# A GRU with a quantised MLP and experts: w_hh loaded on SyncE's queue, quantisation moved by two slots

## The diff under test

The load of w_hh is issued by SyncE, as the fifth transfer of its queue, behind the first group of x, both halves of w_ih and cond, and ahead of the rest of x; ScalarE's queue keeps the two bias loads. All numbers of the quantisation's slots grow by two, so it runs in slots 2 to 36 in place of 0 to 34.

```diff
-Q_ABS, Q_SUM, Q_RED, Q_CLIP, Q_INV, Q_DIV, Q_TERN = 0, 12, 13, 14, 15, 16, 17
+Q_ABS, Q_SUM, Q_RED, Q_CLIP, Q_INV, Q_DIV, Q_TERN = 2, 14, 15, 16, 17, 18, 19
 QUANT = range(Q_TERN + 18)
...
             e.dma_start(cond[:, :, :], condT).then_inc(S["ld_bias"], 16)
+            e.dma_start(whf[:, :, :], w_hh).then_inc(S["ld_whh"], 16)
             e.dma_start(xf[:, :, GROUP:1024], xT[:, :, GROUP:1024]).then_inc(S["ld_x"], 16)
...
         def _(e):
-            e.dma_start(whf[:, :, :], w_hh).then_inc(S["ld_whh"], 16)
             e.dma_start(bias[:, 0, :], b_ih).then_inc(S["ld_bias"], 16)
```

## The program it belongs to

```python
# GRU cell, 256 times one after the other
gi = x @ W_ih + b_ih            # needs no h: projected ahead
gh = h @ W_hh + b_hh
r, z = sigmoid(i_r + h_r), sigmoid(i_z + h_z)
n = tanh(i_n + r * h_n)
h = (1 - z) * n + z * h
# ternary weights of the MLP behind it
scale = 1 / clip(mean(abs(w)), EPS_Q)
wq = clip(round(w * scale), -1, 1) / scale
```

## Baseline

| what | value |
|---|---|
| time, median of 3 runs | 589.34 us (588.9 to 591.26) |
| profiled execution: its time, its span | 589.29 us, 587.4 us |
| TensorE matmul busy | 542.8 us (92%) |
| VectorE busy | 403.7 us (69%) |
| ScalarE busy | 265.5 us (45%) |
| TensorE, 7 to 8 us: busy, granted clock | 0.00 us, 1.00 |
| TensorE, 10 to 13 us: busy, granted clock | 3.00 us, 0.50 |
| TensorE, 14 to 15 us: busy, granted clock | 1.00 us, 1.00 |
| first matmul of the projection, of GRU step 0 | 8.85 us, 16.60 us |
| weights of the quantisation (wgf, wdf) landed | 14.45 us, 16.3 us |
| first operation of the quantisation | 18.36 us |

### Profiler output for the unedited kernel

One profiled execution on the slowest core, in us unless ns is written; L12 is line 12 of the kernel. 1 busy time (PEld: TensorE's weight loads), 2 busy tenths in 40 slices (PEclk: granted clock), 3 DMA queues, 4 the chain that ended last, 5 costly groups with the idle time before them and its releaser, 6 DMA issues.

```text
span 587.4 us, 25747 instructions
## 1 busy us (share of the span) xinstructions
PE 542.8 (92%) x10437; PEld 504.3 (86%) x10438; DVE 403.7 (69%) x1775; ACT 265.5 (45%) x1223; POOL 209.3 (36%) x402
## 2 busy tenths in 40 slices
PE   7899997687779999999999999999999999898996
PEld 5799886565569999999999999999999998798996
DVE  4666756667664787778777777787777776665654
ACT  3455555555533454454444444444445443332332
POOL 0244445544611234145133241351232315622432
PEclk8655555555557999999999999999999999899999
DMA  8324433232210012011101120112001102102321
GB/s 317 112 74 165 128 130 117 83 85 65 56 40 1 27 50 68 21 39 30 57 2 39 41 74 21 31 30 66 12 8 62 34 28 55 40 16 55 86 63 35
DMA packets 26791, 36.16 MB, mean 62 GB/s; under 512 B 4848, under 2 KB 19376, under 8 KB 26544
## 3 DMA queue, kind: packets, MB, share of 16 engines
q1 hardware_dynamic: 26240, 33.72, 18.8%
q10 hardware_dynamic: 432, 0.79, 0.4%
HBM read 30.63 MB, written 3.87 MB: 59 GB/s over the span
## 4 chain that ended last, share of the span: by engine, by line
PE 79%; DVE 8%; ACT 4%; issue 3%; POOL 2%; DMA 2%; SPq 1%; POOLq 0%; DVEq 0%; ACTq 0%
PE bM L630 21%; PE bR L523 15%; PE bZ L523 13%; PE bO L650 10%; PE bN L531 8%; PE bM L505 4%; DVE h L914 3%; PE bA L573 2%; ACT h_mul L713 2%; ACT steps L716 1%; PE bO L505 1%; PE bA L587 1%; DMA wf<-in_w_ih 1%; POOL act_lo L1222 1%; DVE act L1089 1%
## 5 line engine op out<-in xcount | busy, mean ns | idle before, releaser
L523 PE MATMUL bR<-h,whh_hi 128*128 128x16 f16 x2048 | 149.4, 175 | 30.0 <-DVE h L914 28.0
L630 PE MATMUL bM<-xc_hi,w13s 128*128 128x256 f32 x800 | 171.7, 294 | 0.7 <-DVE act L1084 0.7
L523 PEld LDWEIGHTS bR<-h,whh_hi 128*128 128x128 f16 x2048 | 110.7, 99 | 54.6 <-DVE h L914 42.7
L1222 POOL TENSOR_TENSOR act_lo<-act,act_hi 128x256 fp32r<-128x256 f32 x100 | 74.4, 744 | 165.9 <-ACT act_hi L782 73.7
L630 PEld LDWEIGHTS bM<-xc_hi,w13s 128*128 128x128 f32 x800 | 125.7, 192 | 1.8 <-DVE act L1084 1.1
L711 ACT ACTIVATE n_mul<-bR 128x8 f32<-128x8 f32 x256 | 46.6, 182 | 168.7 <-PE bR L523 168.4
L523 PE MATMUL bZ<-h,whh_hi 128*128 128x16 f16 x2048 | 117.5, 172 | 0.0
L630 PE MATMUL bM<-xc_lo,w13s 128*128 128x256 f32 x400 | 99.2, 291 | 0.8 <-POOL xc_lo L1213 0.8
L523 PEld LDWEIGHTS bZ<-h,whh_hi 128*128 128x128 f16 x2048 | 98.6, 98 | 0.0
L914 DVE TENSOR_TENSOR_SCAN h<-h_mul,steps 128x24 f16<-128x24 f32 x256 | 58.5, 228 | 56.4 <-ACT steps L716 56.1
L894 DVE TENSOR_TENSOR_SCAN n_sum<-n_mul,bN 128x24 f32<-128x24 f32 x256 | 51.5, 201 | 55.1 <-ACT n_mul L711 51.3
(11 more groups left out here) (186 smaller groups left out, 1078.9 us busy)
## 6 DMA issues: line engine op xcount, KB each, us to landing
stage<-in_w SPq DMA_DIRECT2D x37, 256.0 KB, 2.7
wt<-c_scratch SPq DMA_DIRECT2D x80, 64.0 KB, 2.8
gi_scratch<-gis SPq DMA_DIRECT2D x7, 384.0 KB, 3.3
gi<-gi_scratch SPq DMA_DIRECT2D x7, 384.0 KB, 3.7
wt<-c_scratch SPq DMA_DIRECT2D x16, 112.0 KB, 2.8
wt<-c_scratch SPq DMA_DIRECT2D x16, 96.0 KB, 2.9
wgf<-in_wgT SPq DMA_DIRECT2D x1, 1408.0 KB, 10.4
wt<-c_scratch SPq DMA_DIRECT2D x16, 80.0 KB, 2.6
```

Source lines behind the costliest of these rows:

```text
L523: mm = e.matmul(wide(sums, slot, c), wt[:, k, g * D + c * P:g * D + (c + 1) * P], h16[:, part, 12 * k + 2:12 * k + 12:3].rearrange("p (w b ...
L630: mm = e.matmul(bM[c % 3][:, 256 * g:256 * g + 256], w13s[:, f, low, g, i % NC, :], xp[:, xb, i % NC, :], start=(i == 0), stop=(i == 5))
L1222: e.tensor_tensor(act_lo[:, c % 2, :], act[:, c % 3, :], act_hi[:, c % 2, :].bitcast(F32), ALU.subtract).then_inc(S["m_lo"], 1)
```

## A guess before measuring

The prediction took the chain of waits before the first recurrent matmul as the bound: 1.8 us from the earlier projection, 1.6 us from the clock, then w_hh's split limiting; likeliest 3.2 us less, 586.1 us, range 584.6 to 588.4 us.

## On the chip

New time over old: 0.9971, so close to no change.

| what | before | after |
|---|---|---|
| median of 20 runs | 589.42 us (588.41 to 592.24) | 587.73 us (586.08 to 591.97) |
| profiled execution: time, span | 589.29 us, 587.4 us | 587.68 us, 585.9 us |
| first matmul of the projection | 8.85 us | 6.49 us |
| w_hh landed | 5.3 us | 10.56 us |
| first GRU matmul | 16.60 us | 14.71 us |

The changed kernel takes 0.9971 of the time before (95% interval 0.9958 to 0.9985): 1.69 us less by the medians.

What follows compares the result with a forecast made beforehand.

Steps and rivals of the forecast that it cites:

- a gain above 0.5%: Whole kernel: faster by over 0.5%, chance 0.55, against 0.40 for within 0.5% and 0.05 for slower by over 0.5%.
- x and w_ih land earlier, and the projection begins 1.8 us earlier: Start: x and w_ih about 2.1 us earlier, so the projection begins at 7.0 instead of 8.8 us.
- The dip of TensorE's clock goes with its idle gap ahead of the projection: Projection: the gap from 7.0 to 8.8 us nearly vanishes; if the clock stays up, 1.6 us more go.
- VectorE's split of w_hh becomes the limit: Ahead of step 0: the split's 0.96 and 1.76 us end near 11.7 us, behind the projection's end near 11.4.
- With the load landed near 8.9 us: Load of w_hh, moved back in the queue: assumed to land near 8.9 us, ahead of VectorE's split.
- The six READY matmuls stand on the chain between the split and step 0: Ahead of step 0: READY (1.24 us) follows the split and ends near 13.0 us.
- What the start wins should stay until the end: Behind the start: 256 steps hang on each other, so the time won there should last to the end.
- The shift of the quantisation by two slots costs nothing: Quantisation, two slots (3.2 us) later: meets its weights at about the same time as before, at no cost.
- w_hh landing near 14.5 us, the way to end slower: Load of w_hh: late landing puts step 0 at 18.5 us, kernel 591.2 us; slower by over 0.5%: chance 0.05.

## Looking back

### Why the prediction was partly right

The main cause of the measured 1.69 us is that the 768 KB of w_hh no longer stand ahead of x and w_ih: in the traces the first GRU matmul moved from 16.60 to 14.71 us. The forecast was 3.2 us less, 586.1 us; measured were 587.73 us, inside the range but by half the gain, and a gain above 0.5%, held likelier than a smaller one, did not come. Most of the rest failed to come because w_hh, the last wait ahead of step 0 as forecast, landed at 10.56 us and not near 8.9; another 0.3 us was lost behind step 0.

**x and w_ih land earlier, and the projection begins 1.8 us earlier: right, a little small.** The first group of x landed 2.1 us earlier and the projection began at 6.49 in place of 8.85 us. It ended at 11.5 us where 11.4 was forecast, but that is luck: the forecast's own terms, 1.8 us for the earlier begin and 1.6 us for the clock off an end at 15.35 us, give 11.95 us, and the begin came half a microsecond sooner than the forecast 7.0 us. The Trainium skill (DMA: Bandwidth & Descriptors, "Issuing engines are not separate DMA queues") says that transfers of all issuing engines share the same 16 DMA engines. This trace agrees: w_hh, from ScalarE's queue, landed in 4.6 us, while x, issued at the same time from SyncE's, took 5.6 us with a third of the bytes, and 3.5 us once w_hh no longer went ahead of it.

**The dip of TensorE's clock goes with its idle gap ahead of the projection: right, and shown.** Behind gaps of 1.87 us (kernel before) and 1.79 us (quantisation alone shifted) the granted clock fell to 0.50; with 5 more warm-up matmuls in the kernel before, and every load where it was, the gap was 1.36 us, the clock stayed at 1.00 and the first GRU matmul came 1.39 us earlier. So most of the 1.89 us at the first step can be had without moving a load, though the times of that run show no gain (ratio 1.0001, 0.9979 to 1.0023). That is not a part to be added to the rest: behind the change the projection ends at 11.5 us and then TensorE waits for the split of w_hh.

**VectorE's split of w_hh becomes the limit: right. "With the load landed near 8.9 us": this term was mis-sized.** In the profiled execution w_hh landed at 10.56 us, in a second one of the same program at 10.22. Of the 16 counts of its landing 14 were there by 8.85 us, as forecast; the last two came at 9.69 and 10.57 us. The Trainium skill (DMA: Bandwidth & Descriptors, "Why a DMA increments its semaphore by 16 and not by 1") says that the engines of a transfer finish independently and only the full count means that all has landed. The trace agrees: VectorE's wait ended with the sixteenth count, and its first operation on w_hh began at 10.59 us. The sum itself holds where the landing is as assumed: with the load moved and the quantisation in its old slots, w_hh happened to land at 9.08 us and step 0 led by 3.36 us. The transfers queued behind are not the whole reason: with all of them held back it landed at 9.2 and 9.6 us, without at 9.1 to 10.6 us. Why an engine is late stays open.

**The six READY matmuls stand on the chain between the split and step 0: right.** Put ahead of the wait for w_hh, with w_hh landing at 10.47 us, the same matmuls let step 0 begin at 13.85 us in place of 14.71, and the kernel took 0.9947 of before (0.9921 to 0.9972).

**"What the start wins should stay until the end": wrong in part.** Between steps 93 and 96, soon behind the experts' first matmuls, TensorE's clock rises from half to full. That rise did not come earlier by as much as the program did (183.98 us before and 182.65 after, 1.3 us, where step 93 came 1.82 us earlier): 0.21 us of the lead were lost in the changed kernel, 0.82 in its second trace, and up to 1.80 us in a variant that was 3.4 us ahead (later transfers held back until w_hh had landed, quantisation two slots further on). That the rise is the reason is read from eleven traces, in which the loss grows with the delay of the rise behind the step; no run moved the rise alone.

**The shift of the quantisation by two slots costs nothing: right.** Alone it gives a ratio of 1.0006 (0.9985 to 1.0028). It is needed, though: with the load moved and no shift the first sum waited 1.14 us for its weights, and the lead fell from 3.36 to 2.15 us in two steps.

**w_hh landing near 14.5 us, the way to end slower:** it did not happen; its landing was never behind 10.6 us. Its time from issue to landing, 7.2 us, did come near the 7.7 us named as the sign of this way; but from an issue at 3.39 us that makes 11.1 us, not 14.5, and with the 4.15 us that the changed kernel took from landing to first step it would still put that step at 15.2 us (an estimate), ahead of 16.6.

### What to carry to other kernels

Order the first loads by who reads them first; a load that is read late takes time from the others even on another queue. Forecast the landing of a load by its last DMA engine, not by bytes over rate, and put a margin of a microsecond or more between it and its reader, or put work that needs nothing from it (here READY) ahead of the wait. What is won at the start has to be followed through every change of TensorE's clock before it is counted at the end.

### What the runs showed of the hardware

The last two of the 16 counts of a 768 KB load came 0.8 and 1.7 us behind the other 14 in the changed kernel; in another run four came late together. Landings lay between 9.08 and 10.56 us with nothing changed ahead of the load in its queue.

TensorE's stretch at half clock, which begins in the sparse first steps (at 18.8 us in the changed kernel, with TensorE busy for 0.38 us from 17 to 18 us; at 20.1 us before), ended between 181.9 and 186.2 us in all eleven traces, whether the program was 0 or 3.4 us ahead at that place. Single stretches at half clock while TensorE was fully or nearly fully busy, at 193, 295 or 504 us, cost up to 2.4 us and came in some executions only.
